# Rows of the normalised input crossed by the DMA engines instead of TensorE, in a gated attention and feed-forward block

### What is the reference?

```python
x = x + tanh(g_xattn[0]) * attention(layernorm(x), ctx_512, ctx_512, Wq, bq, Wk, bk, Wv, bv, Wo, bo)
x = x + tanh(g_ffn[0]) * ffn(layernorm(x), w_gate, w_up, w_down)
# x: (2, 2048, 512) f32; ctx_512: (2, 128, 256); 16 heads of 32; hidden width 1408
# attention: softmax(q k^T / sqrt(32)) v, then Wo and bo
# ffn: every linear quantises its input and its weight to FP4 in blocks of 16 (block maximum / 6 as scale),
#      h = silu(gate) * up
```

### What does the change do?

- TensorE's transposes stay for the first three chunks only. For chunks 3 to 7 (counted from 0), ScalarE writes the high half of each normalised row tile and normalises the tile in place (`x_row`), GpSimd subtracts to get the low half (`x_low`), and SyncE sends both halves of a tile through one DMA transpose into the operands of the projection (`cross_rows`), four a chunk.
- The halves are held in the memory of `of`, the output buffer of the attention, so that VectorE's copy into it (`o_raw`) waits for the DMA transposes of the two rows of tiles that come first, and again of the last two.
- VectorE no longer normalises these chunks, nor takes low halves from PSUM. Its moments of the chunk after next move to the start of the body; the two small operations on them go to GpSimd.
- The input of the chunk after is loaded right behind the last DMA transpose, ahead of the last store of the chunk before and the second half of the residual's load, and no longer at the start of the body.
- The two rows of maxima (`maxima_rows`) go out right behind the last crossing of a weight unit, ahead of the stores and loads of units that followed it. For these chunks ScalarE takes the magnitude of the last weight unit ahead of the exponentials.

```diff
-        xth = sb("xth", [P, KT, CH], f16, ph)
-        xtl = sb("xtl", [P, KT, CH], f16, ph)
+        xthl = sb("xthl", [P, 2, KT, CH], f16, ph)
+        xth, xtl = xthl[:, 0, :, :], xthl[:, 1, :, :]
...
+        x_parts = of.bitcast(f16).rearrange("p t (h d) -> p t h d", h=2)
...
+                def cross_rows(i, t0, t1):
+
+                    if t0 == 0:
+                        sp.wait_ge(s["q_ps"], KT * i)
+                    for t in range(t0, t1):
+                        sp.wait_ge(s["xt_lo"], TC * i + t + 1)
+                        sp.dma_start_transpose(xthl[:, :, :, t * P:(t + 1) * P].rearrange("p h k n -> p (h k) n"),
+                                               x_parts[:, t, :, :].rearrange("p h d -> p (h d)")).then_inc(x_tr[t // 2], 16)
...
                             cross_unit(out_[n])
+                            if n == len(out_) - 1:
+                                maxima_rows(i)
                             if not out_[n].down and n < len(in_):
...
-                    if i + 2 <= last:
+                    if i + 2 <= BY_DMA:
                         sp.wait_ge(s["xt_ps"], KT * (i + 2))
                         sp.dma_start(xc[:], xchunk(x_rows, row_of(i + 2))).then_inc(x_in, 16)
...
+                    across = BY_DMA <= i + 2 <= last
+                    if across:
+                        cross_rows(i + 2, 0, 2)
                     if i >= 1:
                         store(i - 1, 2)
                     residual(i, 0)
+                    if across:
+                        cross_rows(i + 2, 2, TC)
+                    if across and i + 3 <= last:
+                        sp.dma_start(xc[:], xchunk(x_rows, row_of(i + 3))).then_inc(x_in, 16)
                     if i >= 1:
                         store(i - 1, 3)
                     residual(i, 1)
...
+                def x_low(i):
+                    for t in range(TC):
+                        pool.wait_ge(s["xn_ok"], TC * i + t + 1)
+                        g.tensor_tensor(x_parts[:, t, 1, :], xc[:, t, :], x_parts[:, t, 0, :], ALU.subtract
+                                        ).then_inc(s["xt_lo"], 1)
...
                     for w in here:
                         unit_scaled(w)
-                    if i >= 2 and i + 2 <= last:
-                        norm_stats(i + 2)
+                    if BY_DMA <= i + 2 <= last:
+                        x_low(i + 2)
...
-                        pool.wait_ge(s["xn_ok"], TC * (i + 3))
                         residual(i)
...
+                        if i >= BY_DMA and n == 0:
+                            for t in range(2):
+                                pe.wait_ge(x_tr[t], 32 * (i - BY_DMA + 1))
...
+                    if i + 1 < BY_DMA:
+                        transposes(i + 1)
                     if i < last:
-                        transposes(i + 1)
...
+                def x_row(i, t):
+
+                    act.wait_ge(s["shift_ok"], i + 1)
+                    act.wait_ge(s["ol_ok"], HG * (i - 2))
+                    a.activation(x_parts[:, t, 0, :], xc[:, t, :], ACT.Identity, bias=shift[:, t:t + 1],
+                                 scale=rstd[:, t:t + 1])
+                    a.activation(xc[:, t, :], xc[:, t, :], ACT.Identity, bias=shift[:, t:t + 1],
+                                 scale=rstd[:, t:t + 1]).then_inc(s["xn_ok"], 1)
...
-                    for w in here[:-1]:
+                    across = BY_DMA <= i + 2 <= last
+                    if across:
+                        x_row(i + 2, 0)
+                    for w in here if across else here[:-1]:
                         unit_magnitude(i, w)
+                        if across and 1 <= w.slot < TC:
+                            x_row(i + 2, w.slot)
...
                     dve.wait_ge(s["o_ps"], HG * i + hg + 1)
+                    if BY_DMA <= i + 2 <= last and hg % 2 == 0:
+                        dve.wait_ge(x_tr[hg // 2], 32 * (i + 3 - BY_DMA))
                     d.tensor_copy(of[:, hg, :], bank[6][:]).then_inc(s["of_ok"], 1)
...
+                    if 2 <= i <= last - 2:
+                        moments(i + 2)
+                        stats(i + 2)
                     for n in range(TC * HG):
                         maximum(i, n)
...
-                    elif i >= 2:
-                        moments(i + 2)
...
                         if i >= 2 and i + 2 <= last:
                             if hg == 0:
                                 unit_scales(i + 1)
-                            if hg == 1:
-                                normalise(i + 2)
```

More of the change, by code:

```diff
@@ L169, in gated_block @@
                  "kf_ok v_ps mx_ok mx_t md_ok mx_b mx_rd chain_setup fac_ok wsplit_h wsplit_l k_h k_l ks_dma vs_ok bo_ok "
-                 "st_ok ln_a ve_ok rstd_ok shift_ok xn_ok xt_ps xt_hi xt_lo q_ps qf_ok qh_ok ql_ok m_ps m_red "
+                 "st_ok ln_a rstd_ok shift_ok xn_ok xt_ps xt_hi xt_lo q_ps qf_ok qh_ok ql_ok m_ps m_red "
                  "n_ps nh_ok nl_ok nm_dma s_ps exp_ok o_ps of_ok d_ps rd_ok rdm_ok rdx_ok rb_ps on_ok oh_ok ol_ok w_ps "
@@ L177, in gated_block @@
         x_in = sem("x_in")
+        x_tr = [sem(f"x_tr{n}") for n in range(2)]
         qs_dma = [sem(f"qs_dma{p}") for p in range(2)]
@@ L185, in gated_block @@
         last = NCH - 1
+        BY_DMA = 3
         ROWS = 3 * DK + 2
@@ L295, in store_unit, with maxima_rows @@
                                      hl[:, h, :, :]).then_inc(w_st[w.slot], 16)
+                def maxima_rows(i):
+                    p = i % 2
+                    sp.wait_ge(s["nl_ok"], i + 1)
+                    sp.dma_start(qs[p][3 * DK:3 * DK + 1, :, :], nh[:, :]).then_inc(s["nm_dma"], 16)
+                    sp.dma_start(qs[p][3 * DK + 1:3 * DK + 2, :, :], nl[:, :]).then_inc(s["nm_dma"], 16)
                 def exchange(i):
@@ L319, in body @@
                     if i == last - 1:
-                        sp.wait_ge(s["xt_ps"], KT * NCH)
+                        sp.wait_ge(s["xt_lo"], TC * NCH)
                         tiles.load(sp, 0, 0)
                         tiles.load(sp, 0, 1)
-                    if i + 2 <= last:
+                    if i + 2 <= BY_DMA:
                         sp.wait_ge(s["xt_ps"], KT * (i + 2))
@@ L333, in body @@
                                 "p (s n) -> p s n", s=4)).then_inc(ld_raw[2], 16)
[L334 to L337, removed]
+                    if i < 2:
+                        maxima_rows(i)
                     if i == 0:
@@ L416, in norm_stats @@
                 def norm_stats(i):
-                    pool.wait_ge(s["ve_ok"], i + 1)
+                    pool.wait_ge(s["ln_a"], TC * (i + 1))
+                    if i >= 1:
+                        pool.wait_ge(s["xn_ok"], TC * i)
+                    g.tensor_scalar(negmean, lt[:, :, 0], -1.0, None, ALU.mult)
+                    link(g.tensor_scalar(ve, lt[:, :, 1], EPS, None, ALU.add))
                     g.tensor_tensor(rstd, ve, half, ALU.pow).then_inc(s["rstd_ok"], 1)
@@ L483, in body @@
                         rd_parts(i - 1)
+                    if 2 <= i <= last - 2:
+                        norm_stats(i + 2)
                     pool.wait_ge(qs_dma[i % 2], STACK * (i // 2 + 1))
@@ L503, in body @@
                     q_low(i + 1, 3)
+                    if i == 1:
+                        norm_stats(i + 2)
                     if here:
@@ L513, in body @@
                         unit_back(w)
-                    if i < 2:
+                    if i == 0:
                         norm_stats(i + 2)
@@ L628, in q_product @@
                                 pe.wait_ge(s["x1_ok"], TC * (i - 2))
-                        if mt == 0:
+                        if i >= BY_DMA and n == 0:
+                            for t in range(2):
+                                pe.wait_ge(x_tr[t], 32 * (i - BY_DMA + 1))
+                        if mt == 0 and i < BY_DMA:
                             if term == 0:
@@ L648, in max_scores @@
                         pe.wait_ge(s["m_red"], TC * HG * i + n - 3)
-                    elif i < last:
+                    elif i + 1 < BY_DMA:
                         pe.wait_ge(s["xt_lo"], KT * (i + 1) + n + 1)
@@ L912, in body @@
                     if i < last:
-                        x_high(i + 1)
+                        if i + 1 < BY_DMA:
+                            x_high(i + 1)
                         for w in before[0:3]:
@@ L982, in body @@
                         a.activation(pr[:, n % 8, :], bank[2 + n % 4][:], ACT.Exp, scale=cexp).then_inc(s["exp_ok"], 1)
-                        if n == 3:
+                        if n == 3 and not across:
                             for w in here[-1:]:
@@ L1032, in stats @@
                     for t in range(TC):
+                        if i >= 1 and t == 0:
+                            dve.wait_ge(s["shift_ok"], i)
                         dve.wait_ge(s["st_ok"], TC * i + t + 1)
                         d.bn_aggr(lt[:, t, :], st[:, t, :]).then_inc(s["ln_a"], 1)
```

(19 more changed lines are left out.)

### What does the profiler show before the change?

The page is one execution under the profiler, slowest core; times in us unless marked ns, Lnnn a source line. Parts: engine busy times, 40 slices in busy tenths (PEclk is TensorE's granted clock), DMA queues, the critical chain, the costliest instruction groups (busy, mean ns, idle before and its releaser), DMA issues.

```text
span 1090.1 us, 18509 instructions
## 1 busy us (share of the span) xinstructions
PE 1033.6 (95%) x6384; PEld 514.7 (47%) x6384; DVE 928.9 (85%) x1988; ACT 448.3 (41%) x744; POOL 564.2 (52%) x590
## 2 busy tenths in 40 slices
PE   4899889898897999999999999999999999999997
PEld 3345445354453554444444444444444444444443
DVE  5779998988887778999899988898898899899863
ACT  3544655656565452333333333333333333333331
POOL 3265695796866444544544454354445444443532
PEclk8989999999999999999999999999999999999999
DMA  8935686677667644443333242333333332423332
GB/s 270 281 96 197 177 180 181 165 176 196 158 174 199 173 138 114 95 75 91 86 80 94 71 95 65 94 80 86 77 81 90 76 94 75 92 67 91 75 83 46
DMA packets 229388, 131.77 MB, mean 121 GB/s; under 512 B 179021, under 2 KB 196185, under 8 KB 229082
## 3 DMA queue, kind: packets, MB, share of 16 engines
q1 hardware_dynamic: 225184, 124.04, 45.9%
q10 hardware_dynamic: 4154, 7.09, 2.2%
HBM read 57.42 MB, written 19.66 MB: 71 GB/s over the span
## 4 chain that ended last, share of the span: by engine, by line
PE 72%; DVE 13%; DMA 5%; SPq 3%; issue 3%; POOL 2%; ACT 1%; ACTq 0%; DVEq 0%; POOLq 0%
PE bank L1653 40%; PE bank L1694 20%; PE bank L636 4%; DVE nm L1065 2%; PE bank L702 2%; SPq L254 1%; PE bank L730 1%; DMA x_after_attention<-xr 1%; PE bank L655 1%; DVE st L1029 1%; PE bank L716 1%; PE bank L736 1%; DVE probs_out L1070 1%; DVE xr L1075 1%; DVE w_unit L1132 1%
## 5 line engine op out<-in xcount | busy, mean ns | idle before, releaser
L1653 PE MATMUL bank<-gate_up,qf 128*128 128x512 f16 (+1 forms) x2304 | 463.9, 361 | 1.0 <-DMA qf<-xhl 1.0
L1653 PEld LDWEIGHTS bank<-gate_up,qf 128*128 128x128 f16 x2304 | 224.7, 98 | 232.2 <-issue 1.4
L1694 PE MATMUL bank<-down_w,h_across 128*128 128x512 f16 x1056 | 234.8, 381 | 5.8 <-DMA h_across<-h_parts 4.8
L1611 POOL TENSOR_TENSOR h<-h,hsn 128x512 f32<-128x512 f32 (+1 forms) x96 | 93.2, 984 | 143.0 <-DVE hsn L1829 143.0
L1694 PEld LDWEIGHTS bank<-down_w,h_across 128*128 128x128 f16 x1056 | 103.6, 98 | 128.8 <-issue 7.5
L1741 ACT ACTIVATE bank<-h 128x512 f32<-128x512 f32 (+1 forms) x96 | 54.3, 565 | 232.6 <-DVE h L1800 228.4
L1619 POOL TENSOR_TENSOR h_parts<-h,h_parts 128x512 f16<-128x512 f32 (+1 forms) x96 | 101.9, 1075 | 0.0
L1065 DVE TENSOR_REDUCE nm<-bank 128x4 f32<-128x512 f32 x128 | 83.6, 686 | 17.7 <-PE bank L655 17.3
L1732 ACT CAST h_parts<-h 128x512 f16<-128x512 f32 (+1 forms) x96 | 55.9, 583 | 102.0 <-POOL h L1611 102.0
L1780 DVE TENSOR_TENSOR h<-sg,bank 128x512 f32<-128x512 f32 (+1 forms) x96 | 61.1, 636 | 35.5 <-ACT sg L1721 35.5
L1449 POOL TENSOR_TENSOR xc<-xc,xs 128x512 f32<-128x512 f32 x32 | 33.9, 1058 | 110.8 <-DVE xc L1444 110.8
(11 more groups left out here) (182 smaller groups left out, 1616.4 us busy)
## 6 DMA issues: line engine op xcount, KB each, us to landing
qs<-qh SPq DMA_DIRECT2D x64, 128.0 KB
xr<-in_x_dram SPq DMA_DIRECT2D x16, 512.0 KB, 4.2
x_after_attention<-xr SPq DMA_DIRECT2D x32, 256.0 KB, 2.9
xc<-x_after_attention SPq DMA_DIRECT2D x32, 256.0 KB, 3.0
yr<-x_after_attention SPq DMA_DIRECT2D x32, 256.0 KB, 3.0
out_dram<-yr SPq DMA_DIRECT2D x32, 256.0 KB, 2.0
xc<-in_x_dram SPq DMA_DIRECT2D x6, 1024.0 KB, 5.5
qs<-ql SPq DMA_DIRECT2D x28, 128.0 KB
```

The costliest lines, as they stand in the source:

```text
L1611: g.tensor_tensor(blocks(hb[p][:, a:b]), blocks(hb[p][:, a:b]), per_block(hsn[:, a // BLK:b // BLK], WIDE[c] // BLK), ALU.mult).then_inc(s ...
L1653: m = nc.tensor.matmul(bank[banks_of(i, c)[half]][:, 0:WIDE[c]], xt[:, a, :], w[:, kt, col:col + WIDE[c]], start=k == 0, stop=k == 3 * KT - 1)
L1694: m = mm(bank[7][:], across(ft, h), w[:, ft, :], start=ft == 0 and n == 0, stop=ft == FT - 1 and n == 2)
```

### How long did it take before?

| | |
|---|---|
| time, median of three runs | 1091.91 us (1084.01 to 1092.4) |
| the profiled execution | 1091.93 us, span 1090.1 us |
| TensorE busy | 1033.6 us, 95% |
| VectorE busy | 928.9 us, 85% |
| GpSimd busy | 564.2 us, 52% |
| ScalarE busy | 448.3 us, 41% |
| DMA traffic | 131.77 MB, mean 121 GB/s |

### What was predicted before the run?

TensorE, busy some 41 of 44 us in the bodies of chunks 1 to 6, was taken as the bound. 15 to 20 us won and 10 to 20 us lost gave about 1 us less, 1091 us, range 1075 to 1107 us.

### What happened to the run time?

The kernel now needs 4.9% more time.

| | before | after |
|---|---|---|
| time, median | 1091.76 us (1084.01 to 1092.4) | 1144.1 us (1143.04 to 1145.67) |
| the profiled execution | 1091.93 us, span 1090.1 us | 1143.04 us, span 1141.2 us |
| TensorE busy | 1033.6 us | 1051.5 us |
| VectorE busy | 928.9 us | 907.5 us |
| GpSimd busy | 564.2 us | 591.0 us |

The change makes the kernel slower by 52 us: a ratio of 1.0494, with a 95% interval of 1.045 to 1.0537.

The account below looks back on a forecast made before the run.

Parts of the forecast that it names:

- the borrowed buffer: Bodies with DMA transposes: VectorE's copy starts late, costing TensorE 2 to 3 us in each of five, 10 to 15 us.
- The residual's late second half: GpSimd: four more subtractions a body, residual loaded behind 1 MB of input; 0 to 1 us a body, up to 5.
- 15 to 20 us on offer: Bodies of chunks 1 to 6: total gain from fewer transposes, shorter waits for VectorE and earlier rows of maxima.
- 9 us: TensorE in five bodies: 16 transposes fewer in each, 1.8 us of path a body.
- 5 to 10 us: Waits for VectorE before the output projection and the attention: shorter by 1 to 2 us a body.
- most of 3.8 us: Earlier rows of maxima: they remove most of one 3.8 us wait.
- crowded DMA engines: Four more transposes land 2 us later still, input late for moments: 3 to 4 us a body, 1106 us; slower 0.30.

### Why was the prediction wrong?

The prediction was no change, 1091 us with a range of 1075 to 1107 us. The kernel took 1144.1 us against 1091.76.

**The main cause.** The new DMA transposes hold SyncE's queue in the middle of a loop that had almost no time to spare, and what stands behind them in the queue comes late. The loop has three stations: GpSimd's bias sums and low halves, then the queue of SyncE, then the landing of the last store and of the residual that may only be loaded behind it. In chunk 4 of the kernel before, a round of 43.7 us held some 41 us of the loop's own work; the rest were waits for ScalarE and VectorE. The four transposes hold the queue for 2.71 and 4.33 us, those waits are gone, and the round is 50.8 us. GpSimd's wait for the residual grew from 10.8 to 57.3 us between 87 and 420 us. Adding 20 such transposes to the kernel before, with no engine waiting for them, made it slower by 19.7 us; taking them out of the changed kernel gave back 29 of 52 us. This is the largest part, shown from both sides. What was not separated is the time in the queue from the traffic on the DMA engines.

The 29 us are not a fixed price of the transposes. With all of them in place, but the halves in a buffer of their own, the residual loaded ahead of the input and VectorE's moments behind the maxima again, the kernel took 1122.7 us in one execution, 28.3 us above the kernel before. So the cost depends on what stands behind them and who waits for it, and the parts of the loss do not simply add up.

**Where the prediction failed.**

- *What the loss was put down to.* The prediction priced the borrowed buffer: VectorE's copy waits for the landing of the transposes, 2 to 3 us a body, 10 to 15 us in all. The wait was there, and longer (TensorE's longest wait for the copy was 2.6 to 4.5 us in each of the five bodies). But with a buffer of its own for the halves, and VectorE's wait for the transposes gone, the kernel still took 1142.6 us against 1092.3. It ran beside the loop and hid behind it.
- *The mis-sized term.* The residual's late second half, and what GpSimd passes on of it, was put at 0 to 1 us a body. It should have been the main one: the round of the loop grew by 7.2 us in chunk 4, 6.8 of them in the queue, and the five bodies by 8.2 us each on average. The mistake was to count a transpose by its landing time, 3.7 us, and not by the time for which it keeps the queue from what stands behind it, 7.0 us for four, in a loop that the chain of waits of the kernel before already showed between 254 and 310 us:

```profile
254.81 4.21 DMA x_after_attention<-xr
259.04 4.77 DMA xr<-in_x_dram
263.88 2.50 POOL xr L456 x2
...
301.65 5.18 DMA x_after_attention<-xr
306.85 3.38 DMA xr<-in_x_dram
310.30 2.49 POOL xr L456 x2
```

  Here the store, the residual and GpSimd's sums stand on the path in both rounds, 46.4 us apart. The wait of 1.33 us for a DMA looked small because the loop and TensorE were nearly in step; a later landing adds to it at once.
- *The gains.* The 15 to 20 us on offer did not come. (Its terms, 9 us, 5 to 10 us and most of 3.8 us, make some 16 to 23 us; with that the middle of the sum would have been 4 to 5 us faster in place of 1, and no nearer to what came.) TensorE's waits for the rows of maxima did go, 5.8 us before between 87 and 420 us, but its waits for VectorE in front of the output projection were 5.3 us before and 6.2 us after. With neither transposes nor work on the rows, but all else of the change in place, the kernel took 1103.7 us against 1093.4 for the kernel before. TensorE was rid of its 1.8 us a body, and the bodies of chunks 3 to 5 took 45.0, 44.6 and 44.4 us there, against 45.3, 43.1 and 44.8 before, so in these TensorE's work was not what set the length. Only the body of chunk 2 was clearly shorter, 41.1 us against 45.4.
- *The slow side.* The strongest way to be slower was said to be crowded DMA engines, at 3 to 4 us a body and 1106 us. The direction was right; the size was half of what came, 8.2 us a body. The transposes landed in 4.7 us in the median, 1 us above the 3.7 us that the prediction had from the trace, not 2.

**The rest of the 52 us.** Each step is against its own kernel before. Moving the input behind the residual, in the kernel without transposes, took the loss from 23.1 to 17.6 us; the two intervals overlap, so this step is likely and not shown. In chunk 4, store and load took 11.9 us with the 1 MB in front of them and 8.1 us without. Cutting the rows' work on ScalarE and GpSimd to one column took it from 17.6 to 10.3 us. The last 10 us are not settled. In the profile of that run the body of chunk 1 is 6.2 us longer than before (48.9 us, and 42.7), that of chunk 2 is 4.3 us shorter, that of chunk 6 is 2.7 us longer, and 3.9 us are behind the last body, where TensorE waits 3.1 us for the rows of a feed-forward tile. In chunk 1, VectorE's moments of chunk 3 (2.7 us) and the scales of the weight units (2.6 us) now stand between the last maxima and the output projection's sums. In the changed kernel this line on TensorE shows that wait:

```profile
117.09 0.61 PE L743 MATMUL bank<-woh,ohl 128*128 128x512 f16 x1 [3.49 <-DVE xr L1129]
```

Putting these operations elsewhere in chunk 1 wasn't tried.

**What the waits cost on top.** The windows view (stretch, length, busy time of the engines, granted clock, DMA share, GB/s) of the end of chunk 4's body, in the kernel before and then in the kernel after:

```profile
252.90:264.70 11.80, 11.26 (x184) 6.81 (x185) 8.11 (x15) 7.32 (x14) 4.72 (x5) 1.00 0.55 158
```

```profile
281.00:297.30 16.30, 13.51 (x169) 6.22 (x170) 6.69 (x8) 8.02 (x14) 7.14 (x7) 0.71 0.89 213
```

The DMA engines are busy for 0.89 of that time in place of 0.55, and the slowest transpose of this body holds the queue for 2.61 us, where the shortest of all took 1.24. TensorE waits in this stretch for the copy (2.79 us) and is granted 0.71 of its clock, a mix of 1.2 and 2.4 GHz, in place of 1.00. Over the whole run it is busy longer, 1051.5 us in place of 1033.6, with 80 matmuls fewer; the other 33 us of the loss are idle time. How much of the 52 us the clock makes was not measured by itself.

**Plain copies and other queues.** Ordinary DMAs of the same size in place of the transposes were issued in 0.72 us, not 1.34 (medians), but landed no sooner (5.0 us, not 4.7), and the kernel took 1135.4 us, 41.0 us above the kernel before. That is 17.9 us above the kernel with the transposes left out, where the transposes cost 29 us. The Trainium skill ("DMA: Bandwidth & Descriptors", section "Issuing engines are not separate DMA queues") says that DMAs from different engines end on the same 16 DMA engines, and that spreading them saves only the time to start them, which is usually small beside the DMA itself. In these runs it was not small: the 20 transposes held the queue for 37.2 us in all, the plain copies for 16.9 us, and the loss fell from 52 to 41 us with them. Sending the crossings from ScalarE's queue was not tried. The same page ("Rules for kernel authors") asks that a second stream of DMA transposes wait for the full completion of the first; no run here shows it.

### What carries over to other kernels?

Before moving work into a DMA, look for the loop that goes through the issuing queue: from a landing to an engine, to the queue, to a store and back to the landing. Go round it once and take out every wait for something outside it. What is left is the loop's own work, and its distance from the length of the stage is the time to spare: 2 to 3 us of 43.7 here. What holds the queue beyond that can lengthen the stage, even when nobody waits for the new transfer, and another order of the transfers behind may only make another of them late. How much of it comes through has to be measured: 34.2 us of holding cost 19.7 us in the kernel before. A busy share of 95% on TensorE didn't say that taking work off it would help.

### What did the hardware show beside?

- A DMA transpose of 256 KB took 1.24 us of the queue at its shortest, and 3.3 us at its longest in the changed kernel, in the body of chunk 1. Behind the same stacking, two of them held the queue for 2.74 us and the next two for 4.33 us also in the kernel before, where nobody waited for them.
- 1 MB of input landed in a median of 6.2 us in the changed kernel, and in 8.0 us where the transposes ahead of it were left out and it was loaded right behind the first half of the residual.
